# Feed-forward, last slice: gate and residual put into the accumulator three tiles per step from the first step on, none in the last two steps

### What does this kernel compute?

```
mod = (silu(c) @ wmod).reshape(4, 6, 1, 512)
sa, ca, ga, sb, cb, gb = mod[:, 0..5]          # ga, gb: sign kept, size at least 0.25
x = x + ga * attention(layernorm(x) * (1 + ca) + sa)
h = layernorm(x) * (1 + cb) + sb
# feed-forward, 512 -> 2048 -> 512
u = fwht(h * SU_ug) / 64
y = silu(u @ W_gate.T * s_gate) * (u @ W_up.T * s_up)
y = fwht(y * SU_dp) / 64
return x + gb * (y @ W_down.T * s_down)
```

### What does the change do?

The 16 calls of `base` are spread otherwise over the eight steps of the last slice. Before, each step ends with two tiles (step `j`: tiles `2j` and `2j + 1`). After, steps 0 to 3 end with three tiles each, steps 4 and 5 with two, steps 6 and 7 with none. The order of the tiles and the two operations of each stay as they are.

```diff
         BE = B * EB
         LAST = NE - 1
+
+        BASES = (range(0, 3), range(3, 6), range(6, 9), range(9, 12), range(12, 14), range(14, 16), (), ())
...
                 if e == LAST:
-                    b, ib = divmod(j, EB)
-                    for tt in range(ib * NT // EB, (ib + 1) * NT // EB):
-                        base(b, tt)
+                    for n in BASES[j]:
+                        base(n // NT, n % NT)
             close(NE * B - 1)
```

### What did one profiled run look like?

One profiled execution on the slowest core, in us unless ns is written; L12 is line 12 of the kernel. 1 busy time (PEld: TensorE's weight loads), 2 busy tenths in 40 slices (PEclk: granted clock), 3 DMA queues, 4 the chain that ended last, 5 costly groups with the idle time before them and its releaser, 6 DMA issues. The chain is left out here.

```text
span 1144.4 us, 16660 instructions
## 1 busy us (share of the span) xinstructions
PE 1043.5 (91%) x5381; PEld 777.3 (68%) x5381; DVE 678.2 (59%) x1110; ACT 476.8 (42%) x1085; POOL 313.9 (27%) x421
## 2 busy tenths in 40 slices
PE   3788899899989987799589999999999999999997
PEld 1565566556656654576358888888888888888886
DVE  4478877887888767445634344344344344444588
ACT  2286887787778878365521111111111111111100
POOL 1336655665666564255330000000000000000000
PEclk8889999999999998799879999999999999999999
DMA  6242335244433445453141001000100101000042
GB/s 244 56 130 65 103 102 159 71 118 127 132 101 92 112 102 148 153 188 129 38 147 37 19 1 56 1 37 19 37 19 1 38 19 37 19 1 1 1 156 83
DMA packets 45004, 88.60 MB, mean 77 GB/s; under 512 B 4924, under 2 KB 9344, under 8 KB 43400
## 3 DMA queue, kind: packets, MB, share of 16 engines
q1 hardware_dynamic: 42120, 81.45, 23.6%
q10 hardware_dynamic: 2688, 6.29, 1.5%
q0 software_dynamic: 128, 0.03, 0.0%
HBM read 45.80 MB, written 16.79 MB: 55 GB/s over the span
## 5 line engine op out<-in xcount | busy, mean ns | idle before, releaser
L609 ACT ACTIVATE probs<-bank,neg_max 128x512 f32<-128x512 f32 x256 | 178.6, 698 | 78.5 <-DVE neg_max L795 66.0
L1554 DVE SCALAR_TENSOR_TENSOR act_f<-bank,ffn_scale,act_f 128x512 f32<-128x512 f32 x64 | 48.0, 751 | 227.6 <-PE bank L1481 227.6
L795 DVE TENSOR_REDUCE neg_max<-bank 128x1 f32<-128x512 f32 x256 | 170.6, 680 | 19.2 <-PE bank L398 18.3
L1532 ACT ACTIVATE act_f<-bank,ffn_scale 128x512 f32<-128x512 f32 x64 | 44.1, 689 | 324.3 <-PE bank L1481 324.3
L398 PE MATMUL bank<-stack 96*128 96x512 f32 x256 | 122.0, 477 | 29.7 <-ACT probs L609 22.6
L893 POOL TENSOR_SCALAR_AFFINE_SELECT probs_t<-probs_t 128x128 f32<-128x128 f32 x256 | 89.7, 352 | 170.4 <-ACT probs_t L587 169.3
L423 PE MATMUL bank<-ident,probs 128*128 128x128 f32 x640 | 118.0, 284 | 0.4 <-ACT probs_t L587 0.2
L587 ACT ACTIVATE probs_t<-bank 128x128 f32<-128x128 f32 (+3 forms) x256 | 113.6, 444 | 7.2 <-PE bank L423 7.0
L1573 DVE TENSOR_TENSOR acc<-bank,acc 128x512 f32<-128x512 f32 x112 | 77.2, 690 | 53.8 <-PE bank L1499 53.7
L1499 PE MATMUL bank<-wdn_hi,pair_x_hi 128*128 128x512 f32 x256 | 103.0, 402 | 2.2 <-DVE last_y L1598 2.2
L398 PEld LDWEIGHTS bank<-stack 96*128 96x128 f32 x256 | 49.6, 194 | 79.2 <-ACT probs L609 53.5
(11 more groups left out here) (187 smaller groups left out, 1927.4 us busy)
## 6 DMA issues: line engine op xcount, KB each, us to landing
stack<-qk_parts SPq DMA_DIRECT2D x192, 128.0 KB, 2.4
wdn<-in_L_ffn_W_down SPq DMA_DIRECT2D x4, 1024.0 KB, 4.8
attn_d<-attn_out SPq DMA_DIRECT2D x16, 256.0 KB, 2.0
tile_b<-in_L_wmod SPq DMA_DIRECT2D x4, 1024.0 KB, 6.4
wd_d<-wdn SPq DMA_DIRECT2D x4, 1024.0 KB, 4.0
xs<-in_L_attn_x SPq DMA_DIRECT2D x4, 1024.0 KB, 6.7
x_d<-xs SPq DMA_DIRECT2D x16, 256.0 KB, 4.1
raw_dn<-wd_d SPq DMA_DIRECT2D x8, 512.0 KB, 3.2
```

The costliest lines, as they stand in the source:

```text
L609: nc.scalar.activation(probs[:, u % NPB, :], s_bank[s_of[u]][:], ACT.Exp, bias=neg_max[:, g % 2, u:u + 1], accum_out=row_sum[:, g % 2, u:u ...
L795: nc.vector.tensor_reduce(neg_max[:, g % 2, u:u + 1], s_bank[s_of[u]][:], AX.X, ALU.max, negate=True).then_inc(s["neg_max_done"], 1)
L1532: nc.scalar.activation(act_f[:, ib % 2, :], g_bank[ib % 2][:], ACT.Silu, scale=fs[:, 1, e * EB + ib:e * EB + ib + 1]).then_inc(s["silu_don ...
L1554: nc.vector.scalar_tensor_tensor(out=f, in0=u_bank[ib % 2][:], scalar=fs[:, 0, e * EB + ib:e * EB + ib + 1], in1=f, op0=ALU.mult, op1=ALU. ...
```

### How fast was the old version?

| | |
|---|---|
| median of 3 runs | 1148.33 us (1147.23 to 1148.36) |
| the profiled execution, its own time | 1146.15 us |
| its span, first to last instruction | 1144.4 us |
| granted TensorE clock, mean of the core | 0.968 |
| busy: TensorE matmul, VectorE, ScalarE, GpSimd | 91%, 59%, 42%, 27% of the span |
| the last slice, about 1066 to 1144 us | granted clock 1.00 until 1128 us, 0.96 after |
| VectorE busy in 1088 to 1098, 1098 to 1108, 1108 to 1118 us | 9.60, 7.64, 8.49 us |

### Faster or slower?

| | before | after |
|---|---|---|
| median of 7 runs each, side by side | 1147.23 us (1146.18 to 1149.72) | 1150.79 us (1149.72 to 1152.67) |
| the profiled execution, its own time | 1146.15 us | 1150.79 us |
| its span | 1144.4 us | 1149.1 us |

What follows compares the result with a forecast made beforehand. TensorE was taken to pace the last slice, with VectorE short of slack and setting the end after the last step. +4.5 - 2.65 = +1.85 us, plus 0.5 for stores, about +2.4: 1150.7 us, range 1148.4 to 1153.2.

Steps and rivals of the forecast that it cites:

- Removing step 7's two tiles: VectorE's end of the last slice: the two tiles stood between finish(2) and finish(3); taking them out saves 2.65 us.
- Step 1's third tile: VectorE, step 1: the 1.33 us tile overruns 0.84 us of idle, so finish(0) ends 0.4 later, at 1095.7.
- The gate row of batch 2: Load for tile 8: issued near 1096.2, 5.1 to 5.9 us under way, lands near 1101.7; VectorE waits 3.3 us.
- TensorE waits 3.8 us for a bank: Batch 1's down projection: both banks full by 1107.7, finish(1) frees one at 1111.5, so TensorE is 4.1 us late.
- Batch 3's row: Lands near 1122.1; step 7 on TensorE, ready at 1125.1, waits for VectorE until 1125.6: 4.5 us late in all.
- The sum: Whole last slice: +4.5 us of lateness less 2.65 saved at the end gives +1.85 us.
- The 0.5 us for the crowded last stores: End of the kernel: batch 2's store goes out 4.4 us later, straight ahead of the last four; 0.5 added as estimate.
- The rival that three tiles per step are too much for VectorE by themselves: Batch 1's down projection, rows early: TensorE still waits 3 us or more, time 2 to 4 above before; no chance given.
- The other, that the waits for the rows do it alone: Two waits added to the kernel before: 4 us or more slower, with the clock's fall; no chance given.

### Why the kernel became slower, and what the prediction had of it

In the last slice VectorE puts gate and residual into each accumulator tile (a base tile) and, once a batch's down projection is made, empties its four tiles from two alternating PSUM banks (finish). The main cause of the loss: the first base tile of batch 2 (tile 8) was moved up to the end of step 2, where its gate row is not there yet. The row goes into the buffer that finish(0), batch 0's last use of it, has just released, behind that batch's 1 MB store, and lands 6.07 us later. VectorE works in order, so it sat idle for 3.89 us and then had that tile, step 3's activations, three more tiles and step 4's activations to do ahead of finish(1), which empties batch 1's. TensorE, with both banks full, waited 3.40 us, and its granted clock was 0.50 behind the gap. With this one row loaded early and all else as in the change, the kernel took 1145.15 us against 1146.98 before (ratio 0.9983) and the loss was gone.

The traces are compared by one stretch of the last slice, from the start of its first down projection on TensorE to the end of VectorE's last operation on the accumulator: 70.58 us before, 74.54 after. In it TensorE is 6.62 us late at step 7's activations (61.98 us after the stretch began, 55.36 before). By the starts of its matmuls the parts are: 0.41 at batch 0's third down tile; 0.78 more at batch 1's first, whose activations came late; 3.57 more at batch 1's third, which waited for the bank; 1.57 more over the twelve matmuls behind that gap (4.43 us and not 2.86), the clock's part; 0.29 in steps 5 to 7. Less 2.66 in the tail, that is 3.96.

Point by point:

- Removing step 7's two tiles saves 2.65 us at the end: right. With the early steps left as they were and only step 7 emptied, the stretch was 2.63 us shorter and the time 1144.25 us against 1146.56.
- Step 1's third tile makes finish(0) 0.4 us late: right, TensorE was 0.41 late there. (The two numbers that it is worked out from, 1.33 us for the tile against 0.84 of idle, leave 0.49.)
- The gate row of batch 2 lands near 1101.7: right in kind and 0.6 short in size. It took 6.1 us, where the prediction went by the middle of the 5.1 and 5.9 us before; the stretch itself began 0.67 later, so it landed at 1103.0. The prediction did not ask what else goes out differently: the 1 MB `x1` load followed 2.2 us behind the row and not 8.1. That this lengthened the row is not shown.
- TensorE waits 3.8 us for a bank in batch 1's down projection, the activations come just in time, and it is 4.1 late in all: the activations were not in time, and it was 4.76 late (0.41, 0.78 and 3.57), 0.66 more, about what the row was later.
- Batch 3's row ties with TensorE at step 7 and brings 4.1 to 4.5: nearly right. Steps 5 to 7 added 0.29, and loading that row early gave 0.30 of the stretch back.
- The sum left out the clock. That is the term that fell short: "4.5 late in all" was 6.6, and 1.57 of the missing 2.1 are matmuls at half speed behind the gap. With the gap filled by matmuls whose result nobody reads, the granted clock stayed at 1.00, the same twelve matmuls took 2.87 us and the stretch was 1.60 us shorter, with nearly the same waits of VectorE. The prediction priced every matmul at full speed; it had made a gap longer than any in this stretch before (3.8 us against 2.17) and did not ask what the clock does behind it.
- The 0.5 us for the crowded last stores was an estimate, and too much, and so covered a part of the missing clock by luck: from the last accumulator operation to the end of the span it is 2.4 us before (1144.4 - 1142.00) and 2.5 after (1149.1 - 1146.63).

So the mechanism, the direction and the places were right, and the change was undersized: 2.4 us forecast, 3.56 between the medians, 3.96 in the traces. The time itself, 1150.7 forecast and 1150.79 measured, agrees better than it should, by luck, because the kernel before, measured anew beside the change, had a median of 1147.23 us and not 1148.33.

The rival that three tiles per step are too much for VectorE by themselves was tested: with the gate rows of batches 2 and 3 both loaded early they cost 0.78 us, less than the 2.65 us that the tail gives, and the kernel was faster than before (ratio 0.9984). The other, that the waits for the rows do it alone, was tested too: with two tiles per step as before and only the two waits added, TensorE's gap in batch 1's down projection was 0.46 us and the kernel took 1146.60 us against 1146.56 (in its trace the stretch was 1.67 us longer, 1.0 of that in the tail, where the clock fell). It is the wait with the tiles behind it that reaches TensorE.

### What carries over to other kernels?

Work that is moved up on an in-order engine takes its waits along: before moving it, look when the buffer that it reads was last released and how long the refill takes, and count all that stands behind it up to the next operation that another engine needs. Here the 2.65 us were to be had by moving only the last tiles (two, two, two, two, three, three, two and none per step: 1144.25 us against 1146.56), and 1.46 us of them by keeping the change and loading batch 2's row early into a buffer that was dead by then. A new gap on TensorE costs more than its length when the clock falls behind it (here 1.57 us on top of 3.57), so price the matmuls behind a new gap at either clock.

### What did the runs show of the hardware?

- TensorE's clock behind a gap: after 3.40 us idle (the change) and 3.42 us (the change with batch 3's gate row alone loaded early) the next matmuls ran at the low clock, 0.43 us apart; after the change, where the granted clock was 0.50, eight matmuls ran so, and the tenth was at full speed again. After 2.17 us idle in the kernel before it did not fall; after 2.20 us in the kernel before with VectorE's two waits added it fell, six matmuls later. A gap of nearly the same length thus cost no slow matmul in one execution and about 1 us in another.
- A 256 KB gate row took 3.1 to 3.4 us to land with no store ahead of it, and 4.9 to 6.1 us when issued 0.4 us behind a 1 MB store on the same queue. The Trainium skill (DMA: Bandwidth & Descriptors, section "Two DMAs through the same engine are not ordered") says that within one queue of one DMA engine descriptors start in order but are pipelined. The longer times behind the store are compatible with that, though no run here changed the order alone.
- Batch 2's gate row, behind such a store, took 4.9 to 5.1 us where a 1 MB load followed it by 8 us or more, and 5.8 to 6.1 us where one followed it by 2.2 us (three kernels each; no run changed that alone).
